# State-space drives: one GpSimd instruction of 128x2048 for two directions in place of two of 128x1024

## What was changed

GpSimd multiplies the two neighbouring slots of a pair of directions by their common numerator in one instruction; the numerator is read twice by a stride of zero. The count of drives rises by two when that instruction ends. GpSimd's own numerator of the next unit follows the first pair, as it followed the second drive before. Nothing else differs.

```diff
                 for u in range(UNITS):
                     num = NUM[:, u % 2, :]
-                    for k in range(4):
-                        slot = RING[:, (4 * u + k) % SLOTS, :]
-                        if k % 2 == 0:
-                            pool.wait_ge(weight_ready, b * (UNITS * 2) + (2 * u + k // 2 + 1))
+                    for k in (0, 2):
+                        at = (4 * u + k) % SLOTS
+                        slots = RING[:, at:at + 2, :]
+                        pool.wait_ge(weight_ready, b * (UNITS * 2) + (2 * u + k // 2 + 1))
                         if k == 0:
                             pool.wait_ge(num_ready, b * UNITS + (u + 1))
                         if k == 2:
                             pool.wait_ge(num_turned, b * UNITS + (u + 1))
                         by = num if k < 2 else NUMT[:, u % 2, :]
-                        nc.gpsimd.tensor_tensor(slot, slot, by, ALU.mult).then_inc(drive_ready, 1)
-                        if k == 1 and u + 1 < UNITS and u + 1 not in ON_VECTOR:
+                        nc.gpsimd.tensor_tensor(slots, slots, by.unsqueeze(1).to_broadcast([128, 2, T]),
+                                                ALU.mult).then_inc(drive_ready, 2)
+                        if k == 0 and u + 1 < UNITS and u + 1 not in ON_VECTOR:
                             numerator(u + 1)
```

## The computation

```python
def _ssm_scan(u, W_x, W_dt, b_dt, A_log, D_param):
    x_dbl = u @ W_x
    dt = x_dbl[..., :DT_RANK]
    B_mat = x_dbl[..., DT_RANK:DT_RANK + D_STATE]
    C_mat = x_dbl[..., DT_RANK + D_STATE:]
    dt = jax.nn.softplus(dt @ W_dt + b_dt)
    A = -jnp.exp(A_log)
    log_dA = jnp.einsum('bld,dn->bldn', dt, A)
    dB_u = jnp.einsum('bld,bln->bldn', dt, B_mat) * u[..., None]
    log_decay = jnp.cumsum(log_dA, axis=1)
    decay = jnp.exp(log_decay)
    h = decay * jnp.cumsum(dB_u / (decay + 1e-12), axis=1)
    y = jnp.einsum('bldn,bln->bld', h, C_mat)
    return y + u * D_param
...
s1 = xv.reshape(B, H * W, D_INNER)
s2 = s1[:, ::-1]
s3 = jnp.transpose(xv, (0, 2, 1, 3)).reshape(B, W * H, D_INNER)
s4 = s3[:, ::-1]
y1 = scan(s1)
y2 = scan(s2)[:, ::-1]
y3 = scan(s3)
y4 = scan(s4)[:, ::-1]
...
y = y1 + y2 + y3 + y4
```

## Where the time went without the edit

| what | value |
|---|---|
| time, median of 3 runs | 4356.81 us (4354.56 to 4358.51) |
| profiled execution, its own time | 4354.15 us |
| its span in the profile | 4352.2 us |
| granted TensorE clock, mean | 0.929 of full |
| PE busy | 3681.7 us (85%) |
| DVE busy | 3415.6 us (78%) |
| ACT busy | 2916.5 us (67%) |
| POOL busy | 2732.0 us (63%) |
| L446 POOL, drives, x768 | 1859.9 us, mean 2457 ns |
| L848 DVE, scans, x768 | 1702.6 us, mean 2269 ns |
| L614 ACT, guard weights, x384 | 783.3 us, mean 2087 ns |
| L429 POOL, numerators, x96 in this group | 226.7 us, mean 2362 ns |

### Profiler output for the unedited kernel

How to read it: one execution, slowest core, us unless ns; L and a number is a source line. 1 busy time by engine, 2 the same in 40 slices (tenths; PEclk the granted TensorE clock), 3 DMA queues, 4 the chain that set the end, 5 groups by cost and what they waited for, 6 DMA issues and landing times.

```text
span 4352.2 us, 30551 instructions
## 1 busy us (share of the span) xinstructions
PE 3681.7 (85%) x8480; PEld 1533.8 (35%) x8480; DVE 3415.6 (78%) x2244; ACT 2916.5 (67%) x2067; POOL 2732.0 (63%) x1329
## 2 busy tenths in 40 slices
PE   5898888899588888889958888888985888888898
PEld 2333333344233333334423333333442333333344
DVE  6999987286699998728669999872866999986286
ACT  6999973063699997306369999730636999973063
POOL 5999985120499998612049999851205999985120
PEclk8999999899799999989979999998997999998899
DMA  2222320000122232000022223200001222320000
GB/s 66 82 97 97 121 81 8 0 0 2 65 82 97 97 121 80 9 0 0 1 66 86 93 97 121 85 4 0 0 6 61 91 93 92 121 88 0 0 0 8
DMA packets 66722, 241.79 MB, mean 56 GB/s; under 512 B 9044, under 2 KB 9864, under 8 KB 65000
## 3 DMA queue, kind: packets, MB, share of 16 engines
q1 hardware_dynamic: 66536, 239.63, 16.8%
HBM read 229.63 MB, written 9.96 MB: 55 GB/s over the span
## 4 chain that ended last, share of the span: by engine, by line
PE 43%; DVE 22%; issue 17%; POOL 9%; ACT 6%; DMA 1%; DVEq 1%; PEldq 0%; SPq 0%; POOLq 0%; ACTq 0%; PEld 0%
PE PS L1074 42%; DVE ARENA L848 13%; POOL ARENA L446 8%; DVE ARENA L826 2%; DVE PS L765 2%; POOL ARENA L429 1%; ACT ARENA L614 1%; PE PS L1284 1%; ACT ARENA L603 1%; DMA STREAM<-in_x 1%; PEldq L316 0%; ACT L593 0%; ACT PS L593 0%; DVE ARENA L987 0%; ACT L614 0%
## 5 line engine op out<-in xcount | busy, mean ns | idle before, releaser
L1074 PE MATMUL PS<-ARENA,IDENT 128*128 128x512 f32 x3872 | 1870.8, 625 | 386.3 <-DVE ARENA L848 235.1
L446 POOL TENSOR_TENSOR ARENA<-ARENA 128x1024 f32<-128x1024 f32 x768 | 1859.9, 2457 | 67.5 <-ACT ARENA L603 51.8
L848 DVE TENSOR_TENSOR_SCAN ARENA<-PS,ARENA 128x1024 f32<-128x1024 f32 x768 | 1702.6, 2269 | 36.9 <-POOL ARENA L446 25.4
L1074 PE MATMUL PS<-ARENA 128*128 128x512 f32 (+6 forms) x3312 | 1357.9, 570 | 73.0 <-DVE ARENA L752 23.2
L1074 PEld LDWEIGHTS PS<-ARENA,IDENT 128*128 128x128 f32 x3872 | 709.2, 195 | 1545.5 <-DVE ARENA L848 650.3
L1074 PEld LDWEIGHTS PS<-ARENA 128*128 128x128 f32 (+4 forms) x3312 | 593.8, 184 | 824.6 <-issue 701.5
L614 ACT ACTIVATE ARENA<-ARENA,GCOL,A 128x2048 f32<-128x2048 f32 x384 | 783.3, 2087 | 2.4
L408 POOL TENSOR_TENSOR ARENA<-ARENA 96x1024 f32<-96x1024 f32 (+1 forms) x136 | 324.3, 2385 | 407.2 <-ACT ARENA L531 396.6
L603 ACT ACTIVATE ARENA<-ARENA 128x1024 f32<-128x1024 f32 x192 | 383.9, 2000 | 0.0
L704 ACT ACTIVATE ARENA<-ARENA,A 128x4608 f32<-128x4608 f32 x48 | 197.8, 4136 | 146.8 <-PE PS L1074 146.5
L469 POOL COPY ARENA<-ARENA 128x1024 f32<-128x1024 f32 x36 | 60.0, 1680 | 305.6 <-PE PS L1284 247.3
(11 more groups left out here) (145 smaller groups left out, 2698.7 us busy)
## 6 DMA issues: line engine op xcount, KB each, us to landing
ARENA<-bc_rows SPq DMA_DIRECT2D x288, 512.0 KB, 4.3
STREAM<-bc_rows SPq DMA_DIRECT2D x96, 512.0 KB, 3.6
STREAM<-in_x SPq DMA_DIRECT2D x8, 768.0 KB, 9.4
z_rows<-ARENA SPq DMA_DIRECT2D x12, 512.0 KB, 2.6
ARENA<-z_rows SPq DMA_DIRECT2D x12, 512.0 KB, 7.5
ARENA<-in_w SPq DMA_DIRECT2D x8, 576.0 KB, 5.3
ARENA<-in_ke SPq DMA_DIRECT2D x4, 1008.0 KB, 9.7
out_x<-STREAM SPq DMA_DIRECT2D x4, 768.0 KB, 4.3
```

Source lines behind the costliest of these rows:

```text
L446: nc.gpsimd.tensor_tensor(slot, slot, by, ALU.mult).then_inc(drive_ready, 1)
L848: v.tensor_tensor_scan(w, a, w, 0.0, ALU.mult, ALU.add).then_inc(h_ready, 1)
L1074: return nc.tensor.matmul(to, w, x, start=start, stop=stop)
```

## On the chip

Slower: a run takes 3.3% more time than it did.

| | before | changed |
|---|---|---|
| time, median | 4357.66 us (4354.56 to 4359.48) | 4502.35 us (4500.94 to 4504.34) |
| span of the profiled execution | 4352.2 us | 4500.3 us |
| granted TensorE clock, mean | 0.929 | 0.918 |
| DVE busy | 3415.6 us | 3537.5 us |
| POOL busy | 2732.0 us | 2608.3 us |

The changed kernel is slower: the ratio is 1.0333, 95% interval 1.0315 to 1.0351. GpSimd is busy 124 us less and VectorE 122 us more, with the same number of VectorE instructions. Of GpSimd's 124 us only some 50 are work saved (384 pairs, 0.13 us each); some 72 stood in its bars before without being work, as in 72 places the drive behind a VectorE numerator was held back by 1.0 us (four drives in 10.29 us instead of 9.29). The lines of the kernel behind L446 are one higher in the changed kernel: L833 is L834 there, L826 is L827, L848 is L849.

What follows compares the result with a forecast made beforehand. It took GpSimd to set the pace up to unit 10 and VectorE, almost never idle in the state-space stage, after that. 4357 + 167 - 3 = 4521 us; it predicted 4518 us, range 4450 to 4545, slower 0.88.

Steps and rivals of the forecast that it cites:

- Numerators wait for the end of GpSimd's instruction: L833 from unit 11: VectorE's numerator needs about 1.1 us itself and must wait for GpSimd's running instruction to end.
- Size of the stall: L833 from unit 11: each numerator grows 2.2 to 2.3 us; 19 per image, 76 x 2.2 = 167 us lost.
- Joining saves GpSimd little: Drives up to unit 10: 0.15 us gained per pair, 12 us, less some 2.3 us per image; net 3 us.
- The later first drive of a pair costs nothing: From unit 11: later readiness costs nothing more, since scans start 1.7 to 4 us after their drives are done.

## Review

### Why the prediction was right in its cause and somewhat high in its size

The main cause of the measured outcome: a VectorE multiply with both inputs in SBUF made next to no progress here while a GpSimd multiply ran: 1.08 of its 1.20 us were still to come when that one ended. The change made GpSimd's instruction (the drives, L446) 4.52 us long where it was 2.33. The 76 such multiplies on VectorE (the numerators, L833), the engine that sets the pace of the stage, went from a mean of 2.37 to 4.01 us, 124.8 us in all, and waits for TensorE that follow from them added 26.6 us; the time grew by 144.7 us. With the long instruction only in those 76 places the kernel took 4516.23 us, with it in all the other 308 places and not in these 4367.95 us, against 4354.88 us before, timed beside them, and 4502.35 us for the full change. With all instructions long, but GpSimd held back until VectorE's numerator was done, the numerator took 1.20 us and the kernel 4476.59 us.

- **Numerators wait for the end of GpSimd's instruction** (right). It was read from the kernel before, where numerators ended 1.1 us after the end of a drive. In the changed kernel they end 1.08 us after the end of the long one. (One numerator that the prediction read this way, the one of 5.50 us, had lasted past two ends and not one; the last section has it.) The Trainium skill, "SBUF — State Buffer", section "Who interferes with whom", states that a VectorE instruction with two SBUF inputs contends with a GpSimd instruction that reads SBUF, and its section "Summary: rules for kernel authors" that the second to issue is blocked until the first has finished. By that rule the trace agrees: a numerator issued 1.01 us into GpSimd's 4.52 us took 4.59 us, while scans with one input in PSUM kept their 2.2 us.
- **Size of the stall** (the mis-sized term). The prediction took 2.2 us more for each of 76 numerators, 167 us. They grew by 1.64 us on the mean, 124.8 us. Two things made the difference. It had held the start of the numerator within GpSimd's instruction fixed at about 1 us; for 72 of the 76 the mean start moved from 1.23 us into the instruction to 1.55 us, so these grew by 1.85 us each. And the first numerator of each of the four images had been the longest before (5.50 us), and fell to 3.33 us instead of growing.
- **A term that was left out**: TensorE. A numerator of 4.59 us left it idle for 4.13 us, its granted clock was then 0.50 for 5 us, and VectorE waited 1.23 us for its sum in the unit after. That adds 26.6 us in all ahead of the multiply that weighs the sums (L826), and it is what shifts 20 of the 28 numerators that started late. With both, the stall comes to 124.8 + 26.6 = 151.4 us, 1.99 us per numerator. So it is partly luck that the forecast came within 16 us: the numerators alone were 42 us below their term, and the term that was left out made up 26.6 of them. The clock as the reason for TensorE's lateness is read from the trace (after the same idle time of 4.13 us the same 24 matmuls took 13.23 us at a mean granted clock of 0.79 and 12.26 us at 0.87, and VectorE waited 1.23 and 0.26 us); no run changed the clock alone. With the numerators at 1.20 us the stretch from 260 to 480 us had a granted clock of 1.00, against 0.94 in the changed kernel, and the wait ahead of the weighing was 14.8 us in the whole launch against 49.2.
- **Joining saves GpSimd little** (right for the work). Two drives took 4.65 us, the joined one 4.52: 0.13 us, where 0.15 was estimated. In the first units, where GpSimd sets the pace, a unit went from 11.59 to 11.29 us. GpSimd is busy 124 us less, but only some 50 us of that is work saved; the rest is time for which its drives had been held back behind VectorE's numerators. What the other 308 joined pairs are worth depends on what they are added to: added to the kernel with the 76 long ones they took away 14 us (at the edge of the noise, and 8 of them from the first numerators), added to the kernel before they cost 13 us.
- **The later first drive of a pair costs nothing** (came out for this kernel only, and the reason was wrong). The prediction argued that scans start 1.7 to 4 us after their drives are done. But the first drive of a pair becomes ready some 2.3 us later, which is more than the 1.7 us of slack, so a wait of 0.6 us was in its own numbers. With short instructions and only the count of the first drive held back, a scan waited 0.61 us, the scans waited 83.5 us for GpSimd in all instead of 25.4, and the kernel took 4379.68 us, 25 us more. In the changed kernel it was 33.1 us, presumably because the stalls of the numerators delay the scans anyway.

Most of the time was forecast from one reading: two timelines laid side by side, with one engine's end explaining the other's length.

### What to carry to other kernels

Where a VectorE instruction with two SBUF inputs runs beside GpSimd work on SBUF, the length of one GpSimd instruction is what VectorE may have to wait, and in a chain of them without a pause it was more. Joining two GpSimd instructions saved 0.13 us per pair here and cost up to 2.2 us, 1.64 on the mean, when such a VectorE instruction met the long one. Where none does, joining still makes the first half ready later: with the pairs joined only there, this kernel lost 13 us. An instruction whose duration varies while its shape doesn't (here 1.3 to 5.5 us) is waiting inside its own bar: subtract its undisturbed length and look at which other engine's instruction ended then.

### What the runs showed of the hardware that was not expected

A VectorE numerator isn't always let in at the first end of a GpSimd instruction after it. In the kernel before, GpSimd ran six drives without a pause from 201.58 us, 2.32 us each, so that ends fell at 210.86, 213.18 and 215.50. The numerator issued at 211.09 ended at 216.59, 1.1 us after the last of them, though one had ended at 213.18. In the steady units the first end was enough: the numerator of 280.96 ended 1.1 us after 282.00. In the same kernel one that was issued only 0.2 us ahead of an end (303.95, with GpSimd's drive from 301.83 and 2.33 long) was let in too, and ended at 305.25. The first numerators of the images in two other runs missed an end as well: with the long instruction everywhere but beside VectorE's numerators, one issued at 211.16, 0.06 us ahead of the end of a drive, ended 1.1 us after the end of the next, and with only the count held back one issued at 214.85 did the same. In all these misses GpSimd had come without a pause from the instructions before; where the first end was enough though a further drive was queued, the running one had followed a pause. What tells the two cases apart wasn't tested. The Trainium skill, "SBUF — State Buffer", section "Summary: rules for kernel authors", has the second to issue blocked until the first finishes; by the trace this holds for the steady units, and at 211.09 the block lasted through the instruction after it as well, for which the measurement decides.
